# State-space stage: the first of the four rows of each product with C moved from VectorE to GpSimd

### Which function is being tuned?

```python
dA = jnp.exp(jnp.einsum('bld,dn->bldn', dt, A))
dBx = jnp.einsum('bld,bln->bldn', dt, Bm) * xs[..., None]

def step(h, inp):
    dA_t, dBx_t, C_t = inp
    h = dA_t * h + dBx_t
    y = jnp.einsum('bdn,bn->bd', h, C_t)
    return (h, y)
h0 = jnp.zeros((b, di, n), x.dtype)
hT, ys = lax.scan(step, h0, (dA.transpose(1, 0, 2, 3), dBx.transpose(1, 0, 2, 3), Cm.transpose(1, 0, 2)))
y = ys.transpose(1, 0, 2) + xs * D
y = y * jax.nn.silu(res)
out = y @ W_out
```

### Which lines change?

GpSimd gets a function `first_of_four`, which multiplies row 0 of H by row 0 of C. It is issued for unit k-1 directly behind the DB of unit k. VectorE's product with C covers rows 1 to 3. A new semaphore, hc_pool, counts GpSimd's rows; TensorE waits for it ahead of row 0 and for hc_done ahead of row 1, and the load of the next C rows waits for both.

```diff
@@ -1003,6 +1003,7 @@
         db_done = m.sem("db_done")
         scanned = m.sem("scanned")
         hc_done = m.sem("hc_done")
+        hc_pool = m.sem("hc_pool")
         y_done = m.sem("y_done")
         z_done = m.sem("z_done")
         mo_out = [m.sem(f"mo_out{n}") for n in range(2)]
@@ -1042,6 +1043,7 @@
                 def load_c(c, q):
 
                     sp.wait_ge(hc_done, c * UNITS + (q * JT + JT))
+                    sp.wait_ge(hc_pool, c * UNITS + (q * JT + JT))
                     load_rows(c, q, 1, c_in)
 
                 def store_mo(c, n):
@@ -1104,6 +1106,7 @@
             @block.gpsimd
             def _(pool):
                 pool.sem_inc(db_done, 8)
+                pool.sem_inc(hc_pool, 8)
                 make_identity(pool, ident, id_ready)
 
                 def carry(c, unit, buf):
@@ -1111,6 +1114,16 @@
                     q, j = divmod(unit, JT)
                     pool.tensor_tensor(HS[:, j, q * QN:(q + 1) * QN], H[buf][:, :, BANK - 1],
                                        MK[:, ds((c + 1) * QN, QN)], ALU.mult)
+
+                def first_of_four(c, k):
+
+                    q, j = divmod(k, JT)
+                    if j == 0:
+                        pool.wait_ge(c_in[q % 2], c * 32 + (16 * (q // 2) + 16))
+                    pool.wait_ge(y_done, c * UNITS + (k + 1))
+                    pool.wait_ge(scanned, c * SCANS + (k * QN + 3))
+                    pool.tensor_tensor(G[k % 2][:, 0, :], H[k % 2][:, 0, :], BQ[q % 2][:, 1, 0, :], ALU.mult
+                                       ).then_inc(hc_pool, 1)
 
                 def add_steps(c, s2, half, src, n):
 
@@ -1138,6 +1151,10 @@
                         pool.tensor_tensor(DB[k % 2][:, :, :], BQ[q % 2][:, 0, :, :],
                                            U[s][:, j, :].unsqueeze(1).to_broadcast([P, QN, BANK]), ALU.mult
                                            ).then_inc(db_done, 1)
+                        if k >= 1:
+                            first_of_four(c, k - 1)
+                        elif not first:
+                            first_of_four(c - 1, UNITS - 1)
                         if k == 3 and last:
                             pool.memset(KS0[:, :, :].bitcast(F32), 1.0).then_inc(id_ready, 1)
                         if k == 11 and not last:
@@ -1152,6 +1169,7 @@
                         if k == 15 and not last:
                             add_steps(c, 1 - s, 1, LN, 2)
                 bodies(pool, body)
+                first_of_four(NCH - 1, UNITS - 1)
                 for half in range(2):
                     pool.wait_ge(dt_sum[half], 48 * (NCH - 1))
 
@@ -1382,8 +1400,10 @@
                         if k == 0:
                             for a in range(JT):
                                 skip(c, a)
-                        pe.wait_ge(hc_done, c * UNITS + (k + 9))
+                        pe.wait_ge(hc_pool, c * UNITS + (k + 9))
                         for n in range(QN):
+                            if n == 1:
+                                pe.wait_ge(hc_done, c * UNITS + (k + 9))
                             mm = pe.matmul(pY[j][:, :], ident[:, :], G[k % 2][:, n, :], start=False,
                                            stop=(q == NQ - 1 and n == QN - 1))
                         mm.then_inc(y_done, 1)
@@ -1531,7 +1551,7 @@
                             dve.wait_ge(c_in[q % 2], c * 32 + (16 * (q // 2) + 16))
                         dve.wait_ge(y_done, c * UNITS + (k + 1))
                         dve.wait_ge(scanned, c * SCANS + (k * QN + QN + 2))
-                        dve.tensor_tensor(G[k % 2][:, :, :], H[k % 2][:, :, :], BQ[q % 2][:, 1, :, :], ALU.mult
+                        dve.tensor_tensor(G[k % 2][:, 1:, :], H[k % 2][:, 1:, :], BQ[q % 2][:, 1, 1:, :], ALU.mult
                                           ).then_inc(hc_done, 1)
                         if k > UNITS - JT:
                             gated(c, s, k - (UNITS - JT + 1))
```

### What does the profiler show before the change?

The page is one execution under the profiler, slowest core; times in us unless marked ns, Lnnn a source line. Parts: engine busy times, 40 slices in busy tenths (PEclk is TensorE's granted clock), DMA queues, the critical chain, the costliest instruction groups (busy, mean ns, idle before and its releaser), DMA issues. The chain is left out here.

```text
span 3057.6 us, 36491 instructions
## 1 busy us (share of the span) xinstructions
PE 2847.3 (93%) x13168; PEld 1457.7 (48%) x13168; DVE 2543.2 (83%) x4091; ACT 1757.2 (57%) x2146; POOL 1001.2 (33%) x652
## 2 busy tenths in 40 slices
PE   7988999989999668999999999999999998959998
PEld 4533434434434234444444444444444442758887
DVE  7569999999999997899999999999999993732222
ACT  4457567566676530677777777777777776111110
POOL 3337667666666753011010110101000000444443
PEclk9999999999999885899999999999999999779999
DMA  7624244343352526554465545655455501546663
GB/s 239 215 90 111 83 117 108 93 117 105 92 129 79 122 54 89 65 76 75 62 88 74 76 75 63 88 74 76 75 63 74 74 11 39 123 144 200 206 201 108
DMA packets 193968, 310.11 MB, mean 101 GB/s; under 512 B 97613, under 2 KB 133990, under 8 KB 179324
## 3 DMA queue, kind: packets, MB, share of 16 engines
q1 hardware_dynamic: 176380, 260.12, 39.9%
q0 software_dynamic: 17408, 47.66, 6.6%
HBM read 237.10 MB, written 53.52 MB: 95 GB/s over the span
## 5 line engine op out<-in xcount | busy, mean ns | idle before, releaser
L895 DVE TENSOR_REDUCE attn_mx<-attn_pX 128x1 f32<-128x512 f32 (+1 forms) x2560 | 1308.0, 576 | 52.7 <-PE attn_pX L798 14.7
L869 ACT ACTIVATE attn_pr<-attn_pS 128x1024 f32<-128x1024 f32 x1024 | 991.6, 1021 | 410.5 <-PE attn_pS L810 410.5
L798 PE MATMUL attn_pX<-attn_ks,attn_qs 48*128 48x512 f32 (+1 forms) x1920 | 660.9, 430 | 6.1 <-DVE attn_mx L895 5.1
L1521 DVE TENSOR_TENSOR_SCAN mamba_h<-mamba_pA,mamba_hs,mamba_db 128x512 f32<-128x512 f32 x512 | 616.8, 1264 | 13.0 <-ACT mamba_pA L1243 12.6
L1387 PE MATMUL mamba_pY<-mamba_g,mamba_ident 128*128 128x512 f32 x1024 | 498.0, 631 | 107.6 <-DVE mamba_g L1534 107.4
L1138 POOL TENSOR_TENSOR mamba_db<-mamba_bq,mamba_u 128x2048 f32<-128x2048 f32 x128 | 580.6, 4537 | 11.6 <-DVE mamba_u L1480 11.6
L798 PEld LDWEIGHTS attn_pX<-attn_ks,attn_qs 48*128 48x128 f32 x1920 | 327.9, 186 | 466.9 <-DVE attn_mx L895 412.4
L1243 ACT ACTIVATE mamba_pA<-mamba_dt,held_an 128x512 f32<-128x512 f32 x512 | 352.1, 690 | 295.2 <-DVE mamba_h L1521 292.5
L810 PE MATMUL attn_pS<-attn_qs,attn_ks 50*128 50x512 f32 x1536 | 466.0, 434 | 2.8 <-ACT attn_pr L869 2.8
L820 PE MATMUL attn_pO<-attn_pr,attn_vs 128*17 128x512 f32 x3072 | 404.2, 598 | 0.8 <-ACT attn_pr L869 0.7
L1387 PEld LDWEIGHTS mamba_pY<-mamba_g,mamba_ident 128*128 128x128 f32 x1024 | 194.0, 199 | 403.2 <-issue 203.7
(11 more groups left out here) (239 smaller groups left out, 2569.2 us busy)
## 6 DMA issues: line engine op xcount, KB each, us to landing
mamba_bq<-bc_d SPq DMA_DIRECT2D x64, 1024.0 KB, 5.3
exp_w<-in_w SPq DMA_DIRECT2D x46, 1024.0 KB, 5.5
attn_ks<-parts_d SPq DMA_DIRECT2D x144, 256.0 KB, 8.9
parts_d<-proj_qp SPq DMA_DIRECT2D x32, 512.0 KB, 5.7
attn_vs<-v_d SPq DMA_DIRECT2D x24, 544.0 KB, 16.0
item_ks<-parts_d SPq DMA_DIRECT2D x48, 256.0 KB, 9.4
attn_qs<-parts_d SPq DMA_DIRECT2D x144, 64.0 KB, 8.4
oraw_d<-attn_oe SPq DMA_DIRECT2D x32, 256.0 KB, 2.1
```

Of the source, the lines that this page charges most:

```text
L798: pe.matmul(pX[bank(s, e)][:, 0:width], QS[slot][rows, pair, qt * P:(qt + 1) * P], KS[slot][rows, pair, keys:keys + width], start=True, st ...
L869: act.activation(PR[2 * (kt % 2) + pair][:, :, :], pS[pair][:, :, :], ACT.Exp, scale=HD ** -0.5).then_inc(p_sb, 1)
L895: dve.tensor_reduce(MX[s % 2][:, col, a:a + 1], pX[bank(s, e)][:, 0:width], AX.X, ALU.max).then_inc(x_max, 1)
L1521: dve.tensor_tensor_scan(H[k % 2][:, n, :], pA[n % 2][:, :], DB[k % 2][:, n, :], HS[:, j, q * QN + n:q * QN + n + 1], ALU.mult, ALU.add).t ...
```

### How long did it take before?

| quantity | value |
|---|---|
| time before, median (lowest to highest) | 3058.38 us (3058.3 to 3058.73) |
| profiled execution: time, span | 3059.3 us, 3057.6 us |
| PE busy | 2847.3 us (93%) |
| DVE busy | 2543.2 us (83%) |
| ACT busy | 1757.2 us (57%) |
| POOL busy | 1001.2 us (33%) |
| scans, L1521, x512 | 616.8 us, mean 1264 ns |
| product with C, L1534, x128 | 297.6 us, mean 2325 ns |
| product with B, L1138, x128 | 580.6 us, mean 4537 ns |
| first and last product with C start at | 196.9 and 1143.7 us |
| 700 to 900 us: PE, DVE, ACT, POOL busy | 188.06, 194.80, 138.40, 135.71 us |
| 700 to 900 us: granted clock of TensorE | 0.98 |

### What was predicted before the run?

The prediction took the turns of GpSimd's and VectorE's products as filling each unit; plain units +5.5, ScalarE-wait units +0.35 and loaded units +0.6 gave about +6.4 us a chunk, +51 over eight: 3110 us, range 3088 to 3134.

### Did it help?

The kernel now needs 0.97% more time.

The changed kernel takes 3086.84 us (median of 4 runs, 3084.62 to 3091.34) against 3058.34 us for the kernel before (4 runs): 1.0097 times as long, 95% interval 1.0085 to 1.0110, or 28.5 us more. The interval lies above 1, so the change is slower clear of the noise, by about 1%. The profiled execution took 3085.92 us with a span of 3084.2 us.

What follows compares the result with a forecast made beforehand.

Steps and rivals of the forecast that it cites:

- ten plain units of a chunk: Units without other work: each goes from about 7.11 us to 7.6 to 7.7, up 0.55 us, +5.5 us a chunk.
- two units with ScalarE's table loads: Units with a ScalarE wait of 0.37 us, which the delay hides: +0.35 us together a chunk.
- four units with other work: Units loaded with activations, DMA issues, the product for U and gates: +0.6 us in all a chunk.
- the turns: VectorE's product with C stands until GpSimd's product with B has finished; the two share something and don't multiply side by side.
- the turns already filled a unit: Before the change, 0.2 + 4.53 + 2.29 = 7.0 us filled the unit, so GpSimd's new row delays the next turn.
- The way to the other side: Rival: products overlap freely, VectorE wins up to 0.55 us in each of 128 units, about 3013 us; chance of faster 0.06.
- the losses to ScalarE and TensorE: Some 25 us taken off VectorE's gain over 128 units, should the products overlap freely.

### Why was the prediction right in its direction and mechanism, and nearly twice too high in its amount?

The forecast was 3110 us (3088 to 3134), slower with a chance of 0.90; the changed kernel takes 3086.84 us, 28.5 us more than before, where 51.6 us more were forecast. The measured median lies 1.2 us below the low end of the range. The steps that failed are three terms of the sum, in us over the eight chunks, and one that wasn't in it:

| term | forecast | measured |
|---|---|---|
| ten plain units of a chunk | +44 | +34.0 |
| two units with ScalarE's table loads | +2.8 | +0.3 |
| four units with other work | +4.8 | -3.1 |
| VectorE's wait behind the last unit | not in the sum | -2.6 |
| all | +51.6 | +28.6 |

**The main cause.** GpSimd's products (that with B, and the new one of a single row with C) and VectorE's product with C don't run at the same time; they take turns. The change takes 0.54 us of work from VectorE's turn (2.29 to 1.75 us) and adds a GpSimd turn of 1.25 us which starts 0.1 us ahead of VectorE's product, so that product stands for 1.03 us. A plain unit goes from 7.11 to 7.59 us. GpSimd can't go ahead in the meantime: its next copy and its next product with B are waiting for the end of VectorE's product, which frees their buffers (1.69 us of idle time in that unit). It was shown by one exchange: with two memsets (1.06 us together) in place of GpSimd's product, the same order and semaphores, three rows on VectorE and row 0 left out of the result, VectorE's product ran beside them in 1.76 us, the unit took 6.58 us and the kernel 3007 us. What the change saves is thus worth 53 us (3060 us for the kernel before, timed beside it, to 3007), and GpSimd's turn costs about 80 us (3007 to 3087). With GpSimd's row written to a spare tile and all four rows left to VectorE, a plain unit took 8.12 us and the kernel 3157 us.

**What takes turns.** Scans of VectorE run beside GpSimd's products at full speed (4.80 us for four, in both kernels); they read the decays from PSUM and DB (and a starting value) from SBUF. The gate products, with one operand in PSUM, keep their 0.68 us, also inside the time of GpSimd's row. The products with two operands in SBUF stand for GpSimd's products, but not for its memsets. The Trainium skill, page "SBUF — State Buffer", sections "SBUF: two separate sides" and "Who interferes with whom", says that GpSimd's port pair is VectorE's second one, that a VectorE instruction with two SBUF inputs contends only with a GpSimd instruction that reads SBUF, and that the pair is locked for a whole instruction. The traces agree with the last two: 2.77 against 1.75 us beside a product, 1.76 us beside a memset, and a product that begins when the other's is over. That it is this port pair no run here shows. The exchange of product and memsets shows that writing to SBUF and GpSimd's being busy aren't the cause; it doesn't separate the reading itself from other differences of a memset and a product.

**Where it could be read beforehand.** The forecast took the turns from one unit of the trace before, in which the product with C took 3.73 us instead of 2.29 and ended 2.16 us after the recorded end of GpSimd's product with B. That step held. So did the next, that the turns already filled a unit: GpSimd's product with B ended at 809.94 and VectorE's product began at 810.00, so a plain unit had no room left between the turns, even though GpSimd was only 33% busy over the span (68% from 700 to 900 us). The idle 2.44 us of GpSimd in each unit was no free time: VectorE's product was running in it.

**The size of a plain unit.** The forecast had +0.55 us in ten units of a chunk, +44 us in all; measured are +0.48 us (7.59 instead of 7.6 to 7.7, from 7.11) and a sum of +34 us. The forecast's own sum for the unit, 0.2 + 4.5 + 1.15 + 1.74, is 7.59 us, exactly what was measured; it was rounded up to 7.6 to 7.7, and the difference to 7.11 taken as 0.55 and not 0.48. That alone is 0.07 us in 80 units, 5.6 us of the 10 that were too much. In chunk 5 two of the units had waited before the change, 0.66 and 0.34 us for ScalarE, and the wait for the turn took the place of that; in the last chunk the order of turns was the other one, at 7.36 us a unit and +2.1 us for the chunk, where +6.4 were forecast.

**The two units with ScalarE's table loads** (units 4 and 6 of a chunk; ScalarE loads the table of another function in them). Forecast was +0.35 us a chunk, from 7.49 us before. They took 7.60 us before and take 7.59 now: the wait for ScalarE, 0.37 us in the row, is replaced by the wait for the turn, and no scan of the changed kernel's stage waits for ScalarE behind the first. This is the step that was misread. The idle time in the row begins at the recorded end of a scan, which reaches beyond the start of the next when nothing is waited for; from start to end the four scans of that unit took 5.28 us instead of 4.80, so the wait was worth 0.48 us, all that the turn costs.

**The loaded units.** Forecast was +0.6 us a chunk, +4.8 us in all, for the four units with other work; measured for units 0, 12, 14 and 15 is -3.1 us in all. Unit 0 got shorter by 0.51 us (8.10 to 7.59), because its gate product of 0.66 us, which has one operand in PSUM, runs between the scans and the product with C, and GpSimd's row is made in that time. In unit 12 the product with C had stood for GpSimd's product with B in six chunks before the change (2.48 to 3.73 us), so the unit changed by -0.2 us over all chunks. In units 14 and 15 the product for U stands for the row instead (1.83 instead of 1.20 us) and the two effects nearly cancel, +0.1 us each; in chunk 8 they are 0.35 and 0.55 us shorter.

**Behind the stage.** The end of the stage gives 2.6 us back that weren't in the sum: VectorE's last gate waits 2.33 instead of 4.89 us for TensorE. In the changed kernel the two passes of row 0 were done earlier, and the six that were left took 2.84 us at a granted clock of 1.00; before, all eight took 5.40 us at 0.68, against 3.70 us at 1.00 elsewhere. So about 1.7 of the 2.6 us go with the clock, and nothing here shows that the change set the clock.

**The way to the other side.** Had the products overlapped freely, the forecast had the change at 3013 us; the run with memsets, in which they do overlap, came to 3007. Against the kernel before, timed beside it, that is 53 us less, where the forecast had 45: the losses to ScalarE and TensorE that were set against VectorE's gain were too high by some 8 us. A plain unit took 6.58 us, so TensorE didn't hold it above what VectorE needs.

### What carries over to other kernels?

Before work goes from VectorE to GpSimd, add up the time of both engines' products that read two operands from SBUF, a unit at a time. If that sum, not either engine's busy share, fills the unit, moving work from VectorE (0.54 us for 512 elements here) to GpSimd (1.25 us) makes the unit longer. Look for it in the timeline as one instruction of a group that is longer than its fellows while the other engine runs, and ends by its usual length after the other's end. What cost VectorE no time here was GpSimd's work beside scans and beside gate products with an operand in PSUM, and GpSimd's memsets, which read nothing.

### What did the runs show of the hardware that I had not expected?

Who gets the next turn is settled by a tenth of a microsecond, and the order then keeps itself up. With GpSimd's row issued at 836.87 and VectorE's product at 836.98 the row goes first and a unit takes 7.59 us; once a memset of 608 elements has made GpSimd late by 0.5 us, VectorE's product goes first, and the unit takes 7.36 us until a longer unit of VectorE turns the order back. The second order leaves GpSimd no idle time. The hand-over itself costs nothing that the trace shows: in both directions the product that stood ends its own length (1.74 and 1.25 us) after the end of the other's, within 0.15 us.
